# Cross-attention scores and attended products on quarters of the TensorE array, in an otherwise unchanged decoder block

## The chip, the cores and the metric

The kernel runs on one core of a Trainium2 chip. The metric is the device time of one execution in microseconds (us), as the median of several runs. One profiled execution gives the trace; its times count from the start of its span. TensorE is PE in the trace (its weight loads are PEld), VectorE is DVE, ScalarE is ACT, GpSimdE is POOL and SyncE is SP.

## The reference

A decoder layer on x of 16 x 128 x 256 with three sublayers, each behind a layer norm and added to x: self-attention over fixed-point-rounded values (stage A), cross-attention to a context of 16 x 128 x 128 (stage B), and a feed-forward layer with two low-rank experts (stage C). The change lies in stage B, which computes:

```python
def _L0_xattn_ref(q, kv, Wq, Wk, Wv, Wo, bo):
    NUM_HEADS = 16
    HEAD_DIM = 64
    ...
    scale = HEAD_DIM ** (-0.5)
    qh = (q @ Wq).reshape(B, N, NUM_HEADS, HEAD_DIM).transpose(0, 2, 1, 3)
    kh = (kv @ Wk).reshape(B, M, NUM_HEADS, HEAD_DIM).transpose(0, 2, 1, 3)
    vh = (kv @ Wv).reshape(B, M, NUM_HEADS, HEAD_DIM).transpose(0, 2, 1, 3)
    scores = jnp.einsum('bhnd,bhmd->bhnm', qh, kh) * scale
    attn = jax.nn.softmax(scores, axis=-1)
    out = jnp.einsum('bhnm,bhmd->bhnd', attn, vh)
    out = out.transpose(0, 2, 1, 3).reshape(B, N, INNER)
    return out @ Wo + bo
```

## The kernel before

The 16 sequences are worked on in G = 4 groups of GB = 4. Within a group a stage walks over NP = 8 slots; one slot handles one pair of heads, so a slot of stage B covers 4 sequences x 2 heads, and stage B has 32 slots, numbered n = 8g + s. Every engine runs its own instruction stream in program order, written out by hand, and the streams meet at semaphores (`wait` before an instruction, `then_inc` behind it).

Projections are split into a high and a low part of the operands (`split3`, three matmuls of type fp32r at L564 to L566). Scores, attended products and transposes are plain f32 matmuls. Each f32 score or attended matmul of the program stands twice in the trace: 8 in a slot are 16 rows there.

One slot n of stage B does on TensorE, in this order (`b_slot`):

- `b_transpose` (L751): 8 transposes of the normalized weights `p_f` of slot n - 3 (LAG = 3), on the whole array.
- `b_block` "q" (6 matmuls of 512 columns) and "v" (6 of 256), then `project` (12 of 256 columns: the attended rows of slot n - 4 times Wo), then `b_block` "k" (3 of 512).
- `b_attend` (L764): values times transposed weights of slot n - 3. Two heads share the array: each takes 64 of its columns and all 128 rows.
- `b_scores` (L776): queries times keys of slot n. Two heads share the array: each takes 64 of its rows and all 128 columns.

In the last slot of a group (s = 7) `normed_T` (8 transposes of the next group's normed rows, L582) stands between the attended products and the scores. In slot s = 0 half of `project` comes ahead of the transposes.

The other engines follow. ACT copies the q block out as `q_sb` (L1096), takes 8 exponentials of the scores of slot n - 1 (L1074) and makes the high part of the attended rows, `oT_hi`, directly from the PSUM bank `o_ps` (L1116). DVE takes the row maxima (L1399), copies the transposed weights (`aT_sb`, L1412), v (L1373) and k (L1390) out of PSUM, inverts the sums (L1445) and makes the low part `oT_lo` (L1454). POOL multiplies the exponentials by the inverted sums (`p_f`, L441).

PSUM has 8 banks: 0 and 1 for the projected output, 2 for q and k in turn (`one_ps`), 3 for v and for the first half of the transposed weights, 4 and 5 for scores, 6 for the second half of the transposed weights, 7 for the attended rows (`o_ps`). Groups 0 and 1 are written out slot by slot; groups 2 and 3 are one hardware loop (`Fori(2, G)`). Behind the 32 slots come three drain slots, which finish the last three attended products while stage C begins.

Of the kernel before, what the change touches and what calls it, by code (L numbers as in the profile page):

```python
# [54 lines left out]
def build(nc, x, ctxT, wqk, wv, wp, b_proj, wB, bo, wiT, wdT, lora_A, lora_AT, lora_BT, top_i, top_v, out):  # L55
# [33 lines left out]
    la0, _, nxt = place("la0", [96, D], F32R, at=nxt)  # L89
    o_sgn = sb("o_sgn", [P, TOK], BF16)  # L90
# [58 lines left out]
    banks = [nc.alloc_psum_tensor(f"bank{i}", [P, 512], F32) for i in range(8)]  # L149
# [5 lines left out]
    one_ps, v_ps = banks[2], banks[3]  # L155
    pT_ps = (banks[3], banks[6])
# [25 lines left out]
    b_pT, b_av, b_ohi, b_olo, b_pj = (sem(n) for n in ("b_pT", "b_av", "b_ohi", "b_olo", "b_pj"))  # L182
    b_z, b_xb, b_x = sem("b_z"), sem("b_xb"), sem("b_x")
# [45 lines left out]
    wo_hi, wo_lo = (w[:, 4:6, :].rearrange("p a (t d) -> p (a t) d", d=D) for w in (wB_hi, wB_lo))  # L229

# [3 lines left out]
    with nc.Block() as block:  # L234
# [325 lines left out]
        def _(pe):  # L560
# [157 lines left out]
            def b_block(g, s, what):  # L718

                if what == "q":  # L720
                    wait(pe, ln_lo, 2 * (G + g) + 2)
                    wait(pe, b_k, NP * g + s)
                    for kt in range(KD):
                        last = split3(one_ps[:, :], [w[kt][:, s * P:(s + 1) * P] for w in (wq_hi, wq_lo)],
                                      [t[:, kt, :] for t in (xnT_hi, xnT_lo)], kt == 0, kt == KD - 1)
                elif what == "k":
                    wait(pe, b_q, NP * g + s + 1)
                    last = split3(one_ps[:, :], [w[:, s * P:(s + 1) * P] for w in (wk_hi, wk_lo)],
                                  [t[:, :] for t in (cT_hi, cT_lo)], True, True)
                else:  # L730
                    wait(pe, b_pT0, NP * g + s - LAG + 1)
# [3 lines left out]
                    for i in range(2):  # L735
                        b = 2 * (s % 2) + i
                        last = split3(v_ps[:, i * QW:(i + 1) * QW], [t[:, b * P:(b + 1) * P] for t in (cT_hi, cT_lo)],
                                      [w[:, col:col + QW] for w in (wvB_hi, wvB_lo)], i == 0, True,
                                      skip_group_check=True)
                last.then_inc(b_blk, 1)  # L740

            def b_transpose(n, half, summed=0):
                wait(pe, b_p, n + 1)
                if isinstance(n, int) and n == 0:
                    wait(pe, a_aT, NP * G)
                wait(pe, b_pT, n)
                for hh in range(2):
                    if hh == 1 and summed:
                        pe.wait_ge(m_sum, summed)
                    for b in range(GB):  # L750
                        last = pe.transpose(pT_ps[hh][:, b * P:(b + 1) * P], p_f[:, half, GB * hh + b, :], ident[:, :])  # L751
                last.then_inc(b_T, 1)

            def b_attend(n, p, v_count):
                wait(pe, b_pT, n + 1)
                wait(pe, b_v, v_count)
                if isinstance(n, int) and n == 0:
                    pe.wait_ge(b_pT0, 1)
                    wait(pe, a_oi, NP * G)
# [32 lines left out]
            def b_slot(g, s, first=False, drain=False, merging=False):  # L792
# [3 lines left out]
                def transposes():  # L796
                    if first and s < LAG:
                        a_transpose(NP * G + s - LAG, (s - LAG) % 2)
                    if lagged:
                        if s == 0:  # L800
                            wait(pe, ln_lo, 2 * (G + g) + 2)
                        if s > 0 and not drain:
                            wait(pe, b_v, NP * g + s)
                        b_transpose(n - LAG, (s - LAG) % 2, s - 3 if merging and s > 3 else 0)
# [18 lines left out]
                if drain:  # L823
                    if s == 0:
                        project((0, 1))
                    transposes()
                    if s == 0:
                        c_low(0, True)
                        project((2, 3))
                    else:  # L830
                        if s < LAG:
                            c_up(0, s - 1)
                        project()
                    attend()
                    return
                if s == 0:
                    if not first:
                        project((0, 1))
# [3 lines left out]
                    if first:  # L842
# [3 lines left out]
                    else:  # L846
                        project((2, 3))
                        b_block(g, s, "k")
                else:
                    transposes()  # L850
                    b_block(g, s, "q")
                    b_block(g, s, "v")
                    project()
                    if merging and s in (3, 4, 5, 6):
                        wait(pe, b_pT, n - LAG + 1)
                        b_merge(s - 3)
                    b_block(g, s, "k")
                attend()
                if s == NP - 1:
                    def free():  # L860
                        wait(pe, b_k, n + 1)
                        wait(pe, b_v, n + 1)
                    normed_T(G + g + 1, free)
                b_scores(g, n, s)
# [5 lines left out]
            with pe.Fori(2, G) as g:  # L870
# [3 lines left out]
            def c_low(g, first):  # L874
                wait(pe, ln_lo, 2 * (2 * G + g) + 2)
                if first:
                    pe.wait_ge(cw_done, 5)
                    pe.wait_ge(b_k, NP * G)
# [73 lines left out]
        def _(act):  # L952
# [109 lines left out]
            def b_slot(g, s, first=False, drain=False, merging=False):  # L1062
# [17 lines left out]
                ahead = 1 <= s <= LAG if first else s == 0 and not drain  # L1080
                if first and s == LAG:
                    act.wait_ge(b_T, 1)
                    wait(act, a_av, NP * G)
                    nc.scalar.copy(aT_sb[:, 0:GB, :].rearrange("p a t -> p (a t)"), pT_ps[0][:, :]).then_inc(b_pT0, 1)
                if not drain:
                    if s == 0 and not first:
                        wait(act, ld_ctx, 16 * (g + 1))
                        wait(act, b_blk, BLOCKS * g)
                        nc.scalar.copy(cT_hi[:, :], cT_raw[:, :]).then_inc(b_chi, 1)
# [6 lines left out]
                    nc.scalar.activation(q_sb[:, s % 2, :], one_ps[:, :], ACT.Copy, scale=-DH ** -0.5).then_inc(b_q, 1)  # L1096
# [11 lines left out]
                if first and s < LAG:  # L1108
                    a_out_sign(NP * G + s - LAG)
                    a_out_high(NP * G + s - LAG)  # L1110
                if lagged:
# [3 lines left out]
                    wait(act, b_pj, n - LAG)  # L1115
                    nc.scalar.copy(oT_hi[:, :], o_ps[:, :]).then_inc(b_ohi, 1)  # L1116
                if s == LAG and not first and not drain:
                    b_y_out(g)
                if s == NP - 1 and not drain:
                    xnT_high(G + g + 1)  # L1120
                if merging and s in (3, 4, 5, 6):
                    merged_high(s - 3)
# [5 lines left out]
            with act.Fori(2, G) as g:  # L1128
# [45 lines left out]
        def _(dve):  # L1174
# [196 lines left out]
            def b_v_rows(g, s):  # L1371
                wait(dve, b_blk, BLOCKS * g + 3 * s + 2)
                V.tensor_copy(v_rows(s), v_ps[:, :].rearrange("p (a c) -> p a c", a=2)).then_inc(b_v, 1)  # L1373
# [10 lines left out]
            def b_k_rows(g, s):  # L1384
# [4 lines left out]
                wait(dve, b_blk, BLOCKS * g + 3 * s + 3)  # L1389
                V.tensor_copy(k_sb[:, s % 2, :], one_ps[:, :]).then_inc(b_k, 1)  # L1390

            def b_slot(g, s, first=False, drain=False, merging=False):
# [8 lines left out]
                if s == 0 and not first and not drain:  # L1401
                    wait(dve, b_chi, g + 1)
                    V.tensor_tensor(cT_lo[:, :], cT_raw[:, :], cT_hi[:, :].bitcast(F32), ALU.subtract).then_inc(b_clo, 1)
                if first and 1 <= s <= LAG:
                    a_out_low(NP * G + s - 1 - LAG)
                if lagged:
# [4 lines left out]
                    for hh in range(1 if first and s == LAG else 0, 2):  # L1411
# [158 lines left out]
```

## Time and profile before

| | us |
|---|---|
| median of 3 runs (lowest to highest) | 642.77 (642.34 to 642.79) |
| the profiled execution: its own time | 642.12 |
| the profiled execution: span of its instructions | 640.3 |
| PE busy in the span | 633.0 (99%) |
| stage B, slots n = 3 to 31, in the trace | 302.94 to 515.97 |

A busy PE in this trace is one with a matmul somewhere between its start and its modelled end. Matmuls overlap each other, so the time that a kind of matmul really costs is read from the distance between starts, not from its duration.

### The profile page before, as it was taken

Reading aid. Unit: us, or ns where it says so; the run is one execution under the profiler, and the core shown is the slowest. Engines: PE = TensorE matmul, PEld = TensorE weight load, DVE = VectorE, ACT = ScalarE, POOL = GpSimd, SP = SyncE. Lnnn points to the kernel's source line nnn. Section 1 sums busy time; section 2 is a strip of 40 time slices with the busy share of each in tenths; the row PEclk is TensorE's granted clock in tenths of the full one; section 3 lists DMA queues with packets and bytes.
Section 4 is the critical chain, followed back from the end, with each engine's and each line's share of the span. In section 5 each row is a group of like instructions: output and inputs, shape, how many; then the busy total and the mean of one; then the engine's idle time right before and its main releaser. Section 6 shows DMA issues by size and latency. Waiting matters only on the chain.

```text
span 640.3 us, 16035 instructions
## 1 busy us (share of the span) xinstructions
PE 633.0 (99%) x5333; PEld 548.3 (86%) x5333; DVE 501.2 (78%) x975; ACT 414.9 (65%) x1458; POOL 346.8 (54%) x742
## 2 busy tenths in 40 slices
PE   8999999999999999999999999999999999999998
PEld 5788888888888888888888888888888888888987
DVE  6888799978998899877777777666667659878765
ACT  4788788888888888887555666565645554434432
POOL 4898376756666666865587675565366433010100
DMA  7954000000000000031100000000000000010010
GB/s 217 383 211 178 1 2 2 2 1 0 0 0 0 0 1 0 16 133 67 48 2 18 1 3 3 16 2 3 1 0 0 0 1 2 1 34 21 12 34 33
DMA packets 10005, 23.14 MB, mean 36 GB/s; under 512 B 1618, under 2 KB 6018, under 8 KB 9058
## 3 DMA queue, kind: packets, MB, share of 16 engines
q1 hardware_dynamic: 7794, 14.63, 6.6%
q0 software_dynamic: 1440, 7.08, 3.1%
q10 hardware_dynamic: 720, 0.79, 0.3%
q8 instruction: 27, 0.44, 0.3%
q14 instruction: 24, 0.20, 0.1%
HBM read 20.40 MB, written 2.10 MB: 35 GB/s over the span
## 4 chain that ended last, share of the span: by engine, by line
PE 92%; POOL 3%; DVE 2%; issue 1%; ACT 1%; DMA 0%; SPq 0%; DVEq 0%; POOLq 0%; ACTq 0%
PE bank L564 21%; PE bank L566 20%; PE bank L565 20%; PE bank L776 5%; PE bank L764 5%; PE bank L751 5%; PE bank L629 5%; PE bank L652 5%; PE bank L618 3%; PE bank L582 2%; PE bank L897 1%; POOL p_int L349 1%; DVE hid L1500 0%; DMA x_sb<-in_x 0%; POOL wv_lo L310 0%
## 5 line engine op out<-in xcount | busy, mean ns | idle before, releaser
L441 POOL TENSOR_SCALAR p_f<-e_sb,rsum 128x128 f32<-128x128 f32 x256 | 90.2, 374 | 83.8 <-DVE rsum L1445 83.4
L349 POOL TENSOR_SCALAR p_int<-e_sb,rsc 128x128 int16<-128x128 f32 x256 | 106.6, 435 | 6.3 <-issue 5.9
L1074 ACT ACTIVATE e_sb<-bank,neg_max 128x128 f32<-128x128 f32 x256 | 90.1, 385 | 4.7 <-DVE neg_max L1399 4.6
L970 ACT ACTIVATE sgn<-bank 128x512 bf16<-128x512 f32 x96 | 54.4, 605 | 33.9 <-PE bank L566 33.9
L985 ACT ACTIVATE e_sb<-si 128x128 f32<-128x128 int16 x256 | 76.1, 314 | 0.2 <-DVE si L1252 0.2
L1230 DVE SCALAR_TENSOR_TENSOR ri<-sgn,bank 128x512 int16<-128x512 bf16 x96 | 63.3, 684 | 12.1 <-ACT sgn L970 10.8
L1096 ACT ACTIVATE q_sb<-bank 128x512 f32<-128x512 f32 x32 | 19.2, 600 | 70.4 <-PE bank L566 70.4
L1074 ACT ACTIVATION_READ_ACCUMULATOR e_sb<-bank,neg_max 128x1 f32 x256 | 57.5, 225 | 0.0
L564 PE MATMUL bank<-xnT_hi,wqk_lo 128*128 128x512 f32 x128 | 53.1, 414 | 1.1 <-DVE ri L1230 0.7
L985 ACT ACTIVATION_READ_ACCUMULATOR e_sb<-si 128x1 f32 x256 | 52.5, 205 | 0.0
L566 PE MATMUL bank<-xnT_hi,wqk_hi 128*128 128x512 f32 x128 | 50.2, 392 | 0.0
L565 PE MATMUL bank<-xnT_lo,wqk_hi 128*128 128x512 f32 x128 | 50.1, 391 | 0.0
L344 POOL TENSOR_TENSOR rsc<-rsum,growth 128x8 f32<-128x8 f32 x32 | 7.4, 232 | 69.8 <-DVE rsum L1286 69.8
L1390 DVE COPY k_sb<-bank 128x512 f32<-128x512 f32 x32 | 22.1, 692 | 27.8 <-PE bank L566 27.7
L1157 ACT CAST oT_hi<-hid 128x512 fp32r<-128x512 f32 x32 | 19.9, 621 | 36.4 <-DVE hid L1500 36.4
L1454 DVE TENSOR_TENSOR oT_lo<-bank,oT_hi 128x512 fp32r<-128x512 f32 x32 | 22.1, 692 | 26.2 <-ACT oT_hi L1116 26.2
L1399 DVE TENSOR_REDUCE neg_max<-bank 128x4 f32<-128x512 f32 x64 | 40.9, 682 | 0.0
L1346 DVE SCALAR_TENSOR_TENSOR si<-s_sgn,bank 128x512 int16<-128x512 bf16 x64 | 40.9, 679 | 0.0
L1412 DVE COPY aT_sb<-bank 128x512 f32<-128x512 f32 x63 | 40.4, 682 | 0.2 <-PE bank L751 0.2
L336 POOL TENSOR_SCALAR veps<-mv 128x4 f32<-128x4 f32 x12 | 3.3, 274 | 64.0 <-DVE mv L1197 63.9
L564 PE MATMUL bank<-wv_hi,xnT_lo 128*128 128x256 f32 x128 | 37.3, 292 | 0.2
L564 PE MATMUL bank<-cw_hi,oT_lo 128*128 128x256 f32 x128 | 36.8, 288 | 0.6 <-DVE oT_lo L1492 0.3
(159 smaller groups left out, 2149.5 us busy)
## 6 DMA issues: line engine op xcount, KB each, us to landing
wB_raw<-in_wB SPq DMA_DIRECT2D x1, 3072.0 KB, 17.6
wB_hi<-in_wB POOLq DMA_DIRECT2D x1, 3072.0 KB, 11.1
wqk_raw<-in_wqk SPq DMA_DIRECT2D x8, 256.0 KB, 8.5
x_sb<-in_x SPq DMA_DIRECT2D x3, 512.0 KB, 16.2
out<-x_sb SPq DMA_DIRECT2D x6, 256.0 KB, 2.2
wqk_hi<-in_wqk POOLq DMA_DIRECT2D x5, 256.0 KB, 7.2
wp_raw<-in_wp SPq DMA_DIRECT2D x1, 1024.0 KB, 13.1
wp_hi<-in_wp POOLq DMA_DIRECT2D x1, 1024.0 KB, 9.1
```

Of the source, the lines that this page charges most:

```text
L349: i = nc.gpsimd.tensor_scalar(p_int[:, half, t, :], e_sb[:, half, t, :], rsc[:, half, t:t + 1], -0.5, ALU.mult, ALU.add)
L441: i = nc.gpsimd.tensor_scalar(p_f[:, half, t, :], e_sb[:, half, t, :], rsum[:, half, t:t + 1], 0.0, ALU.mult, ALU.add)
L564: pe.matmul(out_, wl, mh, start=first, stop=False, **kw)
L565: pe.matmul(out_, wh, ml, start=False, stop=False, **kw)
L566: return pe.matmul(out_, wh, mh, start=False, stop=last, **kw)
L970: nc.scalar.activation(sgn[:, m % 2, :], proj_ps[m % 2][:, :], ACT.Sign).then_inc(a_sgn, 1)
L985: last = nc.scalar.activation(e_sb[:, half, t, :], si[:, i, j * P:(j + 1) * P], ACT.Exp, scale=1.0 / FIX, accum_out=sums[:, t:t + 1])
L1074: last = nc.scalar.activation(e_sb[:, (s - 1) % 2, t, :], s_ps[hh][:, (t % 4) * P:(t % 4 + 1) * P], ACT.Exp, bias=neg_max[:, t:t + 1], sca ...
L1230: V.scalar_tensor_tensor(ri[:, m % 2, :], sgn[:, m % 2, :], -0.5, proj_ps[m % 2][:, :], ALU.mult, ALU.add).then_inc(a_ri, 1)
L1346: V.scalar_tensor_tensor(si[:, i, :], s_sgn[:, i, :], -0.5, s_ps[i][:, :], ALU.mult, ALU.add).then_inc(a_si, 1)
L1399: V.tensor_reduce(neg_max[:, half], s_ps[hh][:, :].rearrange("p (a t) -> p a t", a=GB), AX, ALU.min).then_inc(b_mx, 1)
L1412: V.tensor_copy(aT_sb[:, GB * hh:GB * hh + GB, :].rearrange("p a t -> p (a t)"), pT_ps[hh][:, :]).then_inc((b_pT0, b_pT)[hh], 1)
```

## The change

All cross slots from n = 3 on (`opens_b` names the three that keep the old form) use the array in four quarters of 64 rows x 64 columns for scores and attended products.

- Scores: instead of 8 matmuls of 64 rows x 128 columns there are 16 of 64 x 64; the 128 queries of a head are halved over the two column halves.
- Attended products: instead of 8 matmuls of 128 rows x 64 columns there are 16 of 64 x 64; the 128 keys are halved over the two row halves, and the two halves of a sum are accumulated in PSUM. They are made in two steps of 8, `b_half` between them; in a step the two row halves write to different banks, and in the second step they change banks.
- A slot is now: transposes, q, k, v, `project` (whole), in s = 7 `normed_T`, then the first attended step, scores, second attended step. Slot 0 opens with the transposes as well.
- Banks: the attended rows lie in two banks, 6 and 7, half of each (`o_pair`). The q block is written to bank 7 and the k block to bank 6, so a slot's q block waits until ACT has copied the attended rows of the slot before to `o_raw` in SBUF (`b_raw`, a new copy of 128 x 512 a slot). `oT_hi` and `oT_lo` are made from `o_raw`. v shares bank 2 with the first half of the transposed weights.
- DVE copies k ahead of v, makes `oT_lo` one slot later (behind the `aT_sb` copies), and does the layer-norm pieces (`between`) behind the inversion of the sums. ACT takes the first four exponentials ahead of the q copy in all slots; the copy out of the attended rows is last in a slot. The split of the next group's context (`cT_hi`, `cT_lo`) moves from slot 0 to slot 7 of the group before.
- The loop over groups 2 and 3 is written out on PE, ACT and DVE.

```diff
-    banks = [nc.alloc_psum_tensor(f"bank{i}", [P, 512], F32) for i in range(8)]
+    banks = [nc.alloc_psum_tensor(f"bank{i}", [P, 512], F32) for i in range(6)]
+    pair = nc.alloc_psum_tensor("pair", [P, 1024], F32)
+    banks += [pair[:, 0:512], pair[:, 512:1024]]
+    o_pair = pair[:, :].rearrange("p (a f) -> p a f", a=2)[:, :, 0:TOK // 2]
...
-    one_ps, v_ps = banks[2], banks[3]
-    pT_ps = (banks[3], banks[6])
+    q_ps, k_ps, v_ps = banks[7], banks[6], banks[2]
+    pT_ps = (banks[2], banks[3])
...
                 if what == "q":
+                    out_ = first_qk_ps if opens_b(g, s) else q_ps
                     wait(pe, ln_lo, 2 * (G + g) + 2)
-                    wait(pe, b_k, NP * g + s)
+                    if opens_b(g, s):
+                        wait(pe, b_k, n)
+                    else:
+                        wait(pe, b_raw, n - LAG)
...
+            def b_attend_quarters(n, p, v_count, step):
+
+                if step == 0:
+                    wait(pe, b_pT, n + 1)
+                    wait(pe, b_v, v_count)
+                    wait(pe, b_q, n + LAG + 1)
+                    wait(pe, b_k, n + LAG + 1)
+                else:
+                    wait(pe, b_half, n + 1)
+                for b in range(2):
+                    for keys in range(2):
+                        side = keys ^ step
+                        for hh in range(2):
+                            h0 = (2 * p + hh) * DH
+                            at = slice(keys * DH, (keys + 1) * DH)
+                            last = pe.matmul(o_pair[hh * DH:(hh + 1) * DH, side, b * P:(b + 1) * P],
+                                             v_sb[at, 2 * side + b, h0:h0 + DH], aT_sb[at, GB * hh + 2 * side + b, :],
+                                             start=step == 0 and b == 0, stop=step == 1, skip_group_check=True)
+                last.then_inc((b_half, b_av)[step], 1)
+
+            def b_scores_quarters(n, s):
+                wait(pe, b_q, n + 1)
+                wait(pe, b_k, n + 1)
+                wait(pe, b_e, n)
+                for b in range(GB):
+                    for rows in range(2):
+                        for hh in range(2):
+                            at = b * P + rows * DH
+                            last = pe.matmul(s_ps[hh][rows * DH:(rows + 1) * DH, b * P:(b + 1) * P],
+                                             q_sb[hh * DH:(hh + 1) * DH, s % 2, at:at + DH],
+                                             k_sb[hh * DH:(hh + 1) * DH, s % 2, b * P:(b + 1) * P],
+                                             start=True, stop=True)
+                            if b == GB - 1 and rows == 1:
+                                last.then_inc(b_S, 1)
...
+                transposes()
+                b_block(g, s, "q")
+                b_block(g, s, "k")
+                b_block(g, s, "v")
...
+                project()
                 if s == NP - 1:
                     def free():
-                        wait(pe, b_k, n + 1)
                         wait(pe, b_v, n + 1)
+                        wait(pe, b_pT, n - LAG + 1)
                     normed_T(G + g + 1, free)
...
+                b_attend_quarters(n - LAG, p, v_count, 0)
+                b_scores_quarters(n, s)
+                b_attend_quarters(n - LAG, p, v_count, 1)
...
-            with pe.Fori(2, G) as g:
+            for g in range(2, G):
...
+                        wait(act, b_olo, n - LAG)
+                        nc.scalar.copy(o_raw[:, :].rearrange("p (a f) -> p a f", a=2), o_pair).then_inc(b_raw, 1)
+                        wait(act, b_pj, n - LAG)
+                        wait(act, b_raw, n - LAG + 1)
+                        nc.scalar.copy(oT_hi[:, :], o_raw[:, :]).then_inc(b_ohi, 1)
...
+            def low_rows(n, attended):
+                wait(dve, b_ohi, n + 1)
+                V.tensor_tensor(oT_lo[:, :], attended[:, :], oT_hi[:, :].bitcast(F32), ALU.subtract).then_inc(b_olo, 1)
```

On PE, the end of one ordinary slot and the start of the next in the program before: the last of `project`, the k block (three rows into `cT`), attended products, scores, and then the next slot's transposes and q block.

```order
L565 MATMUL bank<-wB_lo,oT_hi 128x256
L566 MATMUL bank<-wB_hi,oT_hi 128x256
L209 REGISTER_ALU
L564 MATMUL bank<-cT_hi,wB_lo 128x512
L565 MATMUL bank<-cT_lo,wB_hi 128x512
L566 MATMUL bank<-cT_hi,wB_hi 128x512
L764 MATMUL bank<-aT_sb,v_sb 64x128 x8
L776 MATMUL bank<-k_sb,q_sb 128x128 x8
L751 MATMUL bank<-ident,p_f 128x128 x8
L564 MATMUL bank<-xnT_hi,wB_lo 128x512
```

The same place in the changed program. The shapes are those of the written PSUM tile, rows by columns.

```order
L577 MATMUL bank<-wB_lo,oT_hi 128x256
L578 MATMUL bank<-wB_hi,oT_hi 128x256
L806 MATMUL pair<-aT_sb,v_sb 64x128 x8
L819 MATMUL bank<-k_sb,q_sb 64x128 x16
L806 MATMUL pair<-aT_sb,v_sb 64x128 x8
L788 MATMUL bank<-ident,p_f 128x128 x8
L576 MATMUL pair<-xnT_hi,wB_lo 128x512
```

The k block has moved up behind the q block, the scores stand inside the attended products, and the attended products and the scores are 16 matmuls each.

On ACT, one slot of the loop before: the q copy, the exponentials, the attended rows.

```order
L1096 ACTIVATE q_sb<-bank 128x512
L209 REGISTER_ALU
L1074 ACTIVATE e_sb,sums<-bank,neg_max 128x128 x8
L1116 CAST oT_hi<-bank 128x512
L209 ISA
```

And one slot of the changed program, from the attended rows of one slot to those of the next.

```order
L1189 COPY o_raw<-pair 128x512
L1192 CAST oT_hi<-o_raw 128x512
L1140 ACTIVATE e_sb,sums<-bank,neg_max 128x128 x4
L1154 ACTIVATE q_sb<-pair 128x512
L1140 ACTIVATE e_sb,sums<-bank,neg_max 128x128 x4
L1189 COPY o_raw<-pair 128x512
```

A copy per slot is added, and the q copy stands between the two halves of the exponentials.

## Rows read from the trace of the kernel before

**Rows 1.** Page, part 1: busy us (share of the span) and count, by engine.

```profile
PE 633.0 (99%) x5333; PEld 548.3 (86%) x5333; DVE 501.2 (78%) x975; ACT 414.9 (65%) x1458; POOL 346.8 (54%) x742
```

**Rows 2.** Busy time by engine in stage B's slots 3 to 31.

```profile
core 0: us, PE busy (x) PEld busy (x) DVE busy (x) ACT busy (x) POOL busy (x), PEclk, DMA share, GB/s
302.94:515.97 213.03, 213.03 (x1931) 183.55 (x1930) 150.88 (x288) 122.46 (x525) 129.30 (x304) 1.00 0.03 7
```

**Rows 3.** Timeline of weight loads, one ordinary slot: start, us, what, count, [idle before].

```profile
402.01 0.85 PEld L764 LDWEIGHTS bank<-aT_sb,v_sb 128*64 128x64 f32 x16 [0.36 <-issue]
403.03 0.97 PEld L776 LDWEIGHTS bank<-k_sb,q_sb 64*128 64x128 f32 x16 [0.17 <-issue]
404.12 0.86 PEld L751 LDWEIGHTS bank<-ident,p_f 128*128 128x128 f32 x8
404.95 0.19 PEld L564 LDWEIGHTS bank<-xnT_hi,wB_lo 128*128 128x128 f32 x1
...
406.38 0.19 PEld L564 LDWEIGHTS bank<-wB_hi,cT_lo 128*128 128x128 f32 x1 [0.20 <-DVE aT_sb L1412]
...
407.08 0.19 PEld L564 LDWEIGHTS bank<-wB_hi,oT_lo 128*128 128x128 f32 x1
...
408.52 0.19 PEld L564 LDWEIGHTS bank<-cT_hi,wB_lo 128*128 128x128 f32 x1
...
409.43 0.20 PEld L764 LDWEIGHTS bank<-aT_sb,v_sb 128*64 128x64 f32 x4 [0.36 <-issue]
```

**Rows 4.** Weight loads inside those two groups: later parts of the timeline, and durations.

```profile
402.18 0.68 PEld L764 LDWEIGHTS bank<-aT_sb,v_sb 128*64 128x64 f32 x11
...
403.25 0.75 PEld L776 LDWEIGHTS bank<-k_sb,q_sb 64*128 64x128 f32 x12
...
L764 PEld LDWEIGHTS bank<-aT_sb,v_sb x16: 133/137/137, 402.0 to 402.7; 128*64 128x64 f32 x16
...
L776 PEld LDWEIGHTS bank<-k_sb,q_sb x16: 183/188/188, 403.0 to 403.8; 64*128 64x128 f32 x16
```

**Rows 5.** Timeline of weight loads, the last slot of a group.

```profile
393.52 0.85 PEld L764 LDWEIGHTS bank<-aT_sb,v_sb 128*64 128x64 f32 x16 [0.36 <-issue]
394.54 0.85 PEld L582 LDWEIGHTS bank<-ident,xn 128*128 128x128 f32 x8 [0.17 <-issue]
395.57 0.97 PEld L776 LDWEIGHTS bank<-k_sb,q_sb 64*128 64x128 f32 x16 [0.17 <-issue]
396.66 0.19 PEld L564 LDWEIGHTS bank<-wB_hi,oT_lo 128*128 128x128 f32 x1
```

**Rows 6.** Timelines of PE, ACT and DVE: last matmuls of a group, and followers.

```profile
410.24 0.28 PE L764 MATMUL bank<-aT_sb,v_sb 128*64 128x128 f32 x2
...
403.92 0.28 PE L776 MATMUL bank<-k_sb,q_sb 64*128 64x128 f32 x2
404.12 0.33 PE L751 MATMUL bank<-ident,p_f 128*128 128x128 f32 x1
...
410.57 0.59 ACT L1116 CAST oT_hi<-bank 128x512 fp32r<-128x512 f32 x1 [0.52 <-PE bank L764]
...
405.64 1.28 DVE L1412 COPY aT_sb<-bank 128x512 f32<-128x512 f32 x2
```

**Rows 7.** Timeline of ACT in one slot: q copy, and the last exponential's sum.

```profile
406.65 0.60 ACT L1096 ACTIVATE q_sb<-bank 128x512 f32<-128x512 f32 x1 [2.84 <-PE bank L566]
...
409.80 0.25 ACT L1074 ACTIVATION_READ_ACCUMULATOR e_sb<-bank,neg_max 128x1 f32 x1
```

**Rows 8.** Timelines of weight loads: scores in written-out slots, then in looped slots.

```profile
311.32 0.97 PEld L776 LDWEIGHTS bank<-k_sb,q_sb 64*128 64x128 f32 x16 [0.17 <-issue]
...
318.71 0.19 PEld L776 LDWEIGHTS bank<-k_sb,q_sb 64*128 64x128 f32 x2 [0.17 <-issue]
...
470.65 0.97 PEld L776 LDWEIGHTS bank<-k_sb,q_sb 64*128 64x128 f32 x16 [0.17 <-issue]
...
478.03 0.19 PEld L776 LDWEIGHTS bank<-k_sb,q_sb 64*128 64x128 f32 x2 [0.17 <-issue]
```

More of the change, by code:

```diff
@@ L796, in transposes @@
                 def transposes():
-                    if first and s < LAG:
+                    if opens_b(g, s):
                         a_transpose(NP * G + s - LAG, (s - LAG) % 2)
[L799 to L804, printed above, removed]
+                    elif lagged:
+                        b_transpose(g, s, drain, merging)
                 def project(batches=range(GB)):
@@ L1078, in exps @@
                         last.then_inc(b_e, 1)
[L1080 to L1084, printed above, removed]
+                ahead = not (first and s == 0) and not drain
                 if not drain:
[L1086 to L1089, printed above, removed]
                     if ahead:
@@ L1110, in b_slot @@
                     a_out_high(NP * G + s - LAG)
+                if s == LAG and not first and not drain:
+                    b_y_out(g)
+                if merging and s in (3, 4, 5, 6):
+                    merged_high(s - 3)
+                if s == NP - 1 and not drain:
+                    if g < G - 1:
+                        act.wait_ge(ld_ctx, 16 * (g + 2))
+                        act.wait_ge(b_blk, BLOCKS * (g + 1))
+                        nc.scalar.copy(cT_hi[:, :], cT_raw[:, :]).then_inc(b_chi, 1)
+                    xnT_high(G + g + 1)
                 if lagged:
@@ L1127, in _ @@
                 b_slot(1, s, merging=True)
-            with act.Fori(2, G) as g:
+            for g in range(2, G):
                 for s in range(NP):
@@ L1400, in b_slot @@
                                         ALU.min).then_inc(b_mx, 1)
[L1401 to L1404, printed above, removed]
+                if first and 1 <= s < LAG:
                     a_out_low(NP * G + s - 1 - LAG)
+                if drain and s == 0:
+                    low_rows(n - LAG - 1, o_raw)
                 if lagged:
@@ L1416, in b_slot, with values @@
                         c_expert0(0, up, up)
-                if not drain:
+                def values():
                     if first:
@@ L1445, in b_slot @@
                     V.reciprocal(rsum[:, (s - 1) % 2, :], sums[:, :]).then_inc(b_rs, 1)
+                if not opens_b(g, s) and not drain:
+                    if merging and s in (3, 4, 5, 6):
+                        merged_sum(s - 3)
+                    between()
                 if first and s < LAG:
@@ L1463, in _ @@
                 b_slot(1, s, merging=True)
-            with dve.Fori(2, G) as g:
+            for g in range(2, G):
                 for s in range(NP):
```

151 lines of the change are left out of this document (88 added, 63 removed).

## The prediction

> **What bounds the kernel now.** I read the page first, then busy time by stage, then the timeline of one slot. The page says PE 99% [rows 1]; in the stretch of stage B that the change touches PE is busy for 213.03 of 213.03 us, while ACT, DVE and POOL have 122, 151 and 129 us of work in it, at full granted clock [rows 2]. So TensorE sets the time, and the question is what a slot costs there. The timeline of weight loads gives it by distances between starts [rows 3]: attended products from 402.01 to 403.03 (1.02 us), scores to 404.12 (1.09), transposes to 404.95 (0.83), q to 406.38 (1.43), v to 407.08 (0.70), `project` to 408.52 (1.44), k and its end to 409.43 (0.91), a slot of 7.42.
>
> Inside the two groups that the change rewrites, matmuls already run two at a time. From 402.18 on there are 11 loads of attended products, one and then five pairs; less the last load's own 137 ns the 0.68 us are five steps of 0.109 us. Scores give six pairs, (0.75 - 0.188) / 5 = 0.112 a step [rows 4]. Eight steps make 0.87 of the 1.02 us and 0.90 of the 1.09. The rest, 0.15 and 0.19 us, is dead. It lies where the way the array is divided changes: before 402.01 and 403.03 the loads sit idle for 0.36 and 0.17 us with no releaser but "issue", whereas between two blocks on the whole array the next load simply follows (408.52 comes 0.12 behind the one before) [rows 3]. In these places the array seems to run empty before the first load in the new division, and that load is not hidden.
>
> **The change, part by part.**
>
> *Quarters.* The same products in 16 + 16 matmuls instead of 8 + 8, each a quarter of the array instead of a half. If four run together, a step holds four trace matmuls, and attended products and scores are again 8 steps each: no arithmetic is saved. What the step then lasts no row of before shows. Halves side by side in columns step at 0.109, halves by rows at 0.112 [rows 4]; quarters are both, so I take 0.112 and keep 0.109 and 0.115 (once more the 0.003 that the row split costs) as ends. A page of the Trainium skill speaks against it: "TensorE: Matmul & The Clock Gate", Part 3, gives about 4 ns of issue for each further tile that runs along. By that, an estimate, two more tiles make a step 0.120 instead of 0.112, 16 x 0.008 x 29 = 3.7 us dearer in all and the median 641.9 instead of 638.2. The two halves by columns, at 0.109, show no sign of it, so I don't take it.
>
> *Divisions.* Before, a slot goes whole, columns, rows, whole; now whole, quarters, whole. I keep the attended products' 0.15 for entering and leaving, and the scores' 0.19 goes. A slot's attended products and scores then take 16 x 0.112 + 0.15 = 1.94 us against 1.02 + 1.09 = 2.11: 0.17 saved. In the last slot of a group `normed_T` stands between them today, with one more change of division: 393.52 to 396.66 is 3.14 us [rows 5]. Now its 8 transposes follow `project` on the whole array, 8 x 0.109 = 0.87, and 0.87 + 1.94 = 2.81 saves 0.33. There are 29 changed slots (n = 3 to 31), 4 of them last of a group: 25 x 0.17 + 4 x 0.33 = 5.6 us saved. With steps of 0.109 a slot saves 0.22 (7.0 in all), with 0.115 it saves 0.12 (4.1).
>
> *The new wait: `b_raw`.* The q block writes to the bank in which the attended rows of the slot before stand, and waits for ACT's copy of them. Behind it in PE's order stand k, v, `project` and all the rest of the slot. Today ACT starts on attended rows 0.33 us after their last matmuls start (410.24 to 410.57) and takes 0.59 [rows 6]; handing over to a weight load costs about 0.05 (the first of the two `aT_sb` copies, 1.28 / 2 = 0.64 behind 405.64, and the load that it releases at 406.38 [rows 3, 6], 0.10 at most). So the q block may load 0.33 + 0.59 + 0.05 to 0.10 = 0.97 to 1.02 us behind the last attended matmul. Without a wait it would load behind the transposes: 0.20 from the last matmul in the old division to the first transpose (403.92 to 404.12 [rows 6]) and 0.83 for the transposes, 1.03. The transposes just cover it. For the two-bank read, of which there is no row, I take 0.02 us a slot in 28 slots (n = 4 to 31), 0.6 us, between 0 and 0.10 (2.8).
>
> *The rest of ACT and DVE.* ACT must be free when the attended products end. From its first copy on it has: the copy to 0.92, `oT_hi` to about 1.5, four exponentials, q, four exponentials. q copy and eight exponentials span 406.65 to 410.05, 3.4 us [rows 7], so it ends near 5.0 in a slot of 7.2. The q copy would be done near 3.6; the attended products ask for it at 0.20 + 0.83 + 1.43 + 0.7 + 0.7 + 1.44 = 5.3. In the last slot of a group three more casts of 0.6 fit as well, since `normed_T` comes 1.9 us ahead of the end. The 29 new copies of 0.59 are 17 us on top of ACT's 122 of 213 [rows 2]. DVE has the same operations in another order, and its `oT_lo` a slot later is asked for only at `project`, 4 us into the slot. All this is hidden by PE's slot; if that cover were gone ACT would cost at most its own copy, 0.59 a slot.
>
> *Drain.* In the first drain slot the second half of the transposes goes to bank 6 and must wait for `b_raw`, at 1.0, where it would start 0.20 + 0.83 / 2 = 0.6 behind the attended rows: 0.4 us, once.
>
> *Written-out loop.* Scores follow scores after 7.39 us in written-out slots and after 7.38 in looped ones [rows 8]: the loop costs nothing today, and the written-out code shows no wait for code. I cost it at nothing. The three opening slots are unchanged.
>
> *Sum.* 642.12 (the profiled execution) - 5.6 + 0.6 + 0.4 = 637.5. The median of the runs is 0.65 above that execution, so 638.2 as median. The ends: -7.0 + 0.4 gives 636.2; -4.1 + 2.8 + 0.4 gives 641.9.
>
> **Rivals.**
>
> *Only two at a time.* If hardware can't overlap four quarters, or can't issue faster than today (one trace matmul per 0.055 us, half a step [rows 4]), 64 trace matmuls take 3.5 us, and with 0.15 it is 3.67 against 2.11. 25 x 1.56 + 4 x (0.87 + 3.67 - 3.14) = 44.6 us more, with the costs above 45.6: 688. For it: no row shows more than two together. Against it: column halves and row halves each overlap fully, and the program gives the two row halves different banks. It decides from a step of 0.123 on, where the saving is gone (16 x 0.123 + 0.15 = 2.11).
>
> *The array runs empty inside the quarters too.* Attended products to scores and back are two more joints. If each has a gap like today's (0.17, the mean of 0.15 and 0.19), a slot takes 16 x 0.112 + 3 x 0.17 = 2.30: 25 x 0.19 + 4 x 0.03 + 1.0 = 5.9 slower, 648.7. That is also how the change would not do what it says. For it: the loads' idle time is only named "issue", and `b_half` is a new wait of PE for itself. Against it: 0.9 us of scores lie between the two steps, more than the 0.33 after which ACT is free to start on attended rows today, and no gap stands between blocks of one division.
>
> *The way back is late.* If the two-bank copy or ACT's turn makes `b_raw` 0.3 us later than I have it, all but the cover of about 0.06 is paid in 28 slots: 6.7 us, 642.12 - 5.6 + 0.4 + 6.7 = 643.6, as median 644.3. It eats the whole gain from 0.25 late on. For it: the margin is thin. Against it: ACT should be idle for 2 us when the rows come.
>
> **How the numbers follow.** About 0.2% (1.3 us) is what a measurement of this kernel can tell from no change. The forecast has 0.66, its own range 636 to 642 (0.62 faster, 0.04 within 0.2%); the late way back 0.12 (0.04 within, 0.08 slower); two at a time 0.09 and the empty array 0.09, both slower; 0.04 for what I don't see (half faster, half no change). That makes 0.64 faster, 0.10 the same, 0.26 slower. The range of 635 to 644.5 takes in the forecast, the late way back and a little below for the small waits of the v block that vanish (0.03 us a slot are seen in some slots), and leaves out the two dear rivals.
>
> **What the new profile would show.** Ordinary slots of 7.2 us instead of 7.38 to 7.42; attended step, scores and second step as one stretch of about 1.8 us with four loads close together per 0.11 us, and idle loads ("issue") at its two ends alone; the q block's first load right behind the transposes, not "ACT o_raw" as releaser; PE still at 99% or more, with some 930 more matmuls; ACT idle before `o_raw`. The prediction is wrong if steps last 0.12 or more, if the loads idle between attended products and scores, or if PE waits for `o_raw`.

## The result: 641.03 us, a third of the gain forecast

| | before | changed |
|---|---|---|
| median of 20 runs each (lowest to highest), us | 642.67 (642.32 to 643.15) | 641.03 (638.42 to 642.37) |
| ratio of the medians, 95% interval | | 0.9974 [0.9964, 0.9984] |
| profiled execution: its own time, and its span, us | 642.12, 640.3 | 640.28, 638.1 |

The changed kernel is faster by 1.6 us, a little over the 0.2% that can be told from no change, where 4.6 was forecast. Its runs also don't lie together as those of before do. They fall in three groups: 2 at 638.4 to 638.5, 8 at 640.0 to 640.5 (the profiled one among them), and 10 at 641.6 to 642.4; in the last group alone the mean granted clock of TensorE is 0.997 instead of 1.0.

The page's first part of the changed kernel answers to [rows 1]:

```profile
PE 627.1 (98%) x6261; PEld 551.3 (86%) x6261; DVE 513.1 (80%) x976; ACT 429.5 (67%) x1486; POOL 351.9 (55%) x742
```

PE has 928 more matmuls and 5.9 us less busy time, but the span fell by 2.2 only: PE is now idle for 11.0 us instead of 7.3. DVE is busy for 12 us more with one more instruction. PE's idle time, and a part of DVE's 12 us, lead to the cause.

First the part that the change rewrote. The weight loads of the slot that answers to [rows 3] (start, us, what, count, [idle before]):

```profile
401.55 0.42 PEld L806 LDWEIGHTS pair<-aT_sb,v_sb 64*64 64x64 f32 x16
401.93 0.92 PEld L819 LDWEIGHTS bank<-k_sb,q_sb 64*64 64x64 f32 x32
402.81 0.48 PEld L806 LDWEIGHTS pair<-aT_sb,v_sb 64*64 64x64 f32 x16
403.46 0.86 PEld L788 LDWEIGHTS bank<-ident,p_f 128*128 128x128 f32 x8 [0.17 <-issue]
404.30 0.19 PEld L576 LDWEIGHTS pair<-xnT_hi,wB_lo 128*128 128x128 f32 x1
```

From the first attended load to the transposes it is 1.91 us, where it was 2.11. There is no idle time inside, and one of 0.17 behind. PE's matmuls of the same stretch, and ACT's copy of the attended rows, which answers to [rows 6, 7]:

```profile
401.55 0.67 PE L806 MATMUL pair<-aT_sb,v_sb 64*64 64x128 f32 x16
402.04 1.05 PE L819 MATMUL bank<-k_sb,q_sb 64*64 64x128 f32 x32
402.92 0.62 PE L806 MATMUL pair<-aT_sb,v_sb 64*64 64x128 f32 x16
403.46 1.09 PE L788 MATMUL bank<-ident,p_f 128*128 128x128 f32 x8
```

```profile
403.60 0.59 ACT L1189 COPY o_raw<-pair 128x512 f32<-128x512 f32 x1 [2.58 <-PE pair L806]
```

The 32 score rows take 402.92 - 402.04 = 0.88 us, eight steps of four at 0.110. ACT has been idle for 2.58 us when the attended rows are complete, and the q block's first load at 404.30 follows the transposes without a gap.

So an ordinary slot got shorter, as forecast. The distance between the first transposes of one slot and the next, in us, from n = 3 on (the last two are drain slots):

```text
before   7.38 7.38 7.39 7.38 9.23 6.60 7.39 7.38 7.63 7.62 7.61 7.62 9.21 6.64 7.42 7.38
changed  7.15 7.16 7.16 7.16 8.04 7.16 7.35 7.17 7.38 7.39 7.39 9.76 8.04 7.16 7.15 7.16
before   7.37 7.38 7.39 7.38 9.23 6.65 7.42 7.38 7.37 7.38 7.39 7.38 9.23 4.09 4.87
changed  7.76 7.16 7.16 7.16 8.04 7.16 7.16 7.16 7.75 7.16 7.85 7.16 8.04 5.27 4.87
```

Ordinary slots are 7.16. (The four of 7.6 before and 7.4 now hold one more product each.) Five slots stand out: 7.35, 9.76, 7.76, 7.75 and 7.85. The view of waits says for what PE waits in the last four of them, and in the first drain slot (engine, line, what it waits for, us in total, times, longest):

```profile
PE bank L576 <- DVE oT_lo L1464: 3.2, 4, 2.1
...
PE pair L788 <- ACT o_raw L1189: 0.2, 1, 0.2
```

Not for `o_raw`, the new wait that I had worried about (once, 0.2 us, in the drain), but for `oT_lo`, the low part of the attended rows, which DVE makes and `project` reads. Before, this row was not in the list. The rows of `oT_lo` in the changed kernel, and then in the kernel before, say why (instructions, ns min/median/max):

```profile
L1464 DVE TENSOR_TENSOR oT_lo<-o_raw,oT_hi x29: 680/681/3315, 307.5 to 516.0; 128x512 fp32r<-128x512 f32 x29
```

```profile
L1454 DVE TENSOR_TENSOR oT_lo<-bank,oT_hi x32: 691/692/692, 304.7 to 532.5; 128x512 fp32r<-128x512 f32 x32
```

Before, `oT_lo` was the PSUM bank less `oT_hi`, and each of 32 took 0.69 us. Now it is `o_raw` less `oT_hi`, both in SBUF: most take 0.68, six take 1.25 to 3.31, and these six lie in the five long slots (1.43 in the one of 7.35) and in one of 7.17, where the delay cost 0.01. The one of 3.31, with PE's wait for it, and what POOL does meanwhile:

```profile
381.36 3.31 DVE L1464 TENSOR_TENSOR oT_lo<-o_raw,oT_hi 128x512 fp32r<-128x512 f32 x1
384.60 0.68 DVE L1460 COPY k_sb<-pair 128x512 f32<-128x512 f32 x1
...
384.73 0.38 PE L576 MATMUL bank<-wB_hi,oT_lo 128*128 128x256 f32 x1 [2.11 <-DVE oT_lo L1464]
```

```profile
381.34 1.43 POOL L475 TENSOR_TENSOR x_sb<-x_sb,raw_b 128x256 f32<-128x256 f32 x2
382.73 1.40 POOL L322 TENSOR_TENSOR cw_lo<-cw_raw,cw_hi 128x256 fp32r<-128x256 f32 x2
```

POOL runs four operations with two SBUF operands each, from 381.34 to 384.13, and is no slower than elsewhere (0.70 each). `oT_lo` begins 0.02 us behind the first of them and ends 0.54 behind the last. In another long slot it is the same: 1.83 us at 420.11 beside a string of POOL's (operations that follow each other without a gap) that begins at 418.56 and lasts 2.83. That became the theory: DVE's subtraction of two SBUF operands is kept out while POOL's operations run, and `project` pays. The Trainium skill's "SBUF — State Buffer", "SBUF: two separate sides", states such a thing: a DVE instruction with two SBUF inputs needs a pair of ports that GpSimd also uses, and whichever starts first keeps the other out for its whole instruction. The trace agrees on who blocks whom, with `oT_lo` starting 0.02 us behind; here it stays out over all four of POOL's instructions, not one.

### The profile page after: what moved, and what is told of

It reads as the page before. It is cut to its first block, busy times and chain, and to the rows that moved or that the text cites. A ratio compares the mean times of both kernels' runs of the same rounds, so it can differ in the third digit from the quotient of the medians.

```text
span 638.1 us, 17839 instructions
## 1 busy us (share of the span) xinstructions
PE 627.1 (98%) x6261; PEld 551.3 (86%) x6261; DVE 513.1 (80%) x976; ACT 429.5 (67%) x1486; POOL 351.9 (55%) x742
## 4 chain that ended last, share of the span: by engine, by line
PE 88%; DVE 5%; POOL 3%; issue 2%; ACT 1%; DMA 0%; SPq 0%; DVEq 0%; POOLq 0%; ACTq 0%
PE bank L576 17%; PE bank L577 16%; PE bank L578 16%; PE pair L641 5%; PE bank L664 5%; PE pair L806 5%; PE bank L788 5%; PE bank L819 4%; PE pair L576 4%; PE pair L577 4%; PE pair L578 4%; PE pair L630 3%; PE bank L594 1%; DVE oT_lo L1464 1%; POOL p_int L361 1%
## 5 line engine op out<-in xcount | busy, mean ns | idle before, releaser
L453 POOL TENSOR_SCALAR p_f<-e_sb,rsum 128x128 f32<-128x128 f32 x256 | 93.5, 385 | 67.7 <-DVE rsum L1530 67.4
L1189 ACT COPY o_raw<-pair 128x512 f32<-128x512 f32 x29 | 17.0, 585 | 61.2 <-PE pair L806 61.2
L1140 ACT ACTIVATION_READ_ACCUMULATOR e_sb<-bank,neg_max 128x1 f32 x256 | 56.1, 219 | 0.0
L576 PE MATMUL bank<-wB_hi,oT_lo 128*128 128x256 f32 x128 | 36.7, 287 | 3.2 <-DVE oT_lo L1464 3.2
L664 PE MATMUL bank<-k_sb,q_sb 64*128 64x128 f32 x512 | 37.2, 285 | 0.4 <-DVE k_sb L1305 0.4
```

Of the source, the lines that this page charges most:

```text
L453: i = nc.gpsimd.tensor_scalar(p_f[:, half, t, :], e_sb[:, half, t, :], rsum[:, half, t:t + 1], 0.0, ALU.mult, ALU.add)
L576: pe.matmul(out_, wl, mh, start=first, stop=False, **kw)
L664: last = pe.matmul(s_ps[hh][:, b * P:(b + 1) * P], q_sb[hh * DH:(hh + 1) * DH, s % 2, b * P:(b + 1) * P], k_sb[hh * DH:(hh + 1) * DH, s % ...
L1140: last = nc.scalar.activation(e_sb[:, (s - 1) % 2, t, :], s_ps[hh][:, (t % 4) * P:(t % 4 + 1) * P], ACT.Exp, bias=neg_max[:, t:t + 1], sca ...
```

## Experiments

### POOL's work behind `oT_lo`, and `oT_lo` from PSUM

The first keeps the changed kernel and makes POOL start those strings, in groups 1 to 3, only when `oT_lo` is done:

```diff
                 if merging and s in (4, 5, 6, 7):
+                    wait(pool, b_olo, NP * g + s - 3)
                     merged_low(s - 4)
                 if not (first and s == 0):
                     b_weights(NP * g + s - 1, (s - 1) % 2)
+                if not first and s in (0, 1, 2, 4, 5):
+                    wait(pool, b_olo, NP * g + s - 2)
```

> The changed kernel, with POOL's larger additions and subtractions (bias and rows added to x, low parts of the feed-forward weights) held back in stage B's groups 1 to 3 until DVE has made the slot's oT_lo. Theory A: in the changed kernel the subtraction oT_lo, which now has both operands in SBUF, stands still while POOL runs such operations, and project waits for it. Then oT_lo takes 0.68 us in all 29 slots, PE waits for oT_lo 0 instead of 3.2 us, the 9.76 us slot is 7.4, and the time is about 4.3 us below the profiled run of the changed kernel, near 636; the lower mean clock of some of its runs goes too, since it follows PE's 2.1 us wait. Rival B: oT_lo is late because DVE has too much ahead of it in those slots; then waiting POOL changes nothing, 640 to 641. Rival C, on the clock alone: the quarters themselves lower it in some runs; then half of the runs still show 0.997.

The second leaves POOL alone and gives DVE one operand from PSUM, from a bank of the projected output. It leaves out the right value of the low part (and adds a wait for `project`); what differs for DVE's operation is where that operand lies:

```diff
                 wait(dve, b_ohi, n + 1)
+                if attended is o_raw:
+                    wait(dve, b_pj, n)
+                    attended = y_ps[0]
                 V.tensor_tensor(oT_lo[:, :], attended[:, :], oT_hi[:, :].bitcast(F32), ALU.subtract).then_inc(b_olo, 1)
```

> The changed kernel, but oT_lo is subtracted from a PSUM bank (the projected output's) instead of from o_raw, so that one of its operands lies in PSUM as in the kernel before; the low part of the attended rows is therefore not the reference's. POOL's order is untouched. Theory A (two SBUF operands are what stands still): oT_lo takes 0.69 us in every slot, no PE wait for it, near 636. Rival B (DVE's order or load): the stretched slots stay, 640 to 641.

Measured: 635.92 us (635.90 to 636.11), ratio 0.9893 [0.9877, 0.9908], and 636.44 (636.10 to 637.07), 0.9903 [0.9888, 0.9918]; before was 642.83 beside them. In both every ordinary slot is 7.15 to 7.17, no slot is long, PE never waits for this `oT_lo`, and the clock is 1.0 in all runs. DVE's busy time in the first is 508.4 us, so 4.7 of the 12 us more were these collisions. All its `oT_lo` of the changed slots:

```profile
L1467 DVE TENSOR_TENSOR oT_lo<-o_raw,oT_hi x29: 677/682/765, 307.7 to 511.7; 128x512 fp32r<-128x512 f32 x29
```

The second, in the slot that was 9.76, DVE and then POOL:

```profile
380.97 0.68 DVE L1467 TENSOR_TENSOR oT_lo<-bank,oT_hi 128x512 fp32r<-128x512 f32 x1
```

```profile
380.96 1.44 POOL L475 TENSOR_TENSOR x_sb<-x_sb,raw_b 128x256 f32<-128x256 f32 x2
382.36 1.43 POOL L322 TENSOR_TENSOR cw_lo<-cw_raw,cw_hi 128x256 fp32r<-128x256 f32 x2
```

The same four POOL operations begin 0.01 us ahead of the same subtraction, and it takes 0.68 instead of 3.31. So it is the second SBUF operand and POOL together, and not the new order of DVE's work by itself. The first experiment is also the version that beats both kernels; POOL has room for its waits, since no PE wait takes their place.

### Halves in the new order, and the loop

On top of the version with POOL's waits, attended products and scores go back to half arrays, in the new banks and order. And, as a run of its own, the kernel before, with the loop over groups 2 and 3 written out (three times `Fori(2, G)` replaced by `range(2, G)`).

```diff
-                b_attend_quarters(n - LAG, p, v_count, 0)
-                b_scores_quarters(n, s)
-                b_attend_quarters(n - LAG, p, v_count, 1)
+                wait(pe, b_pT, n - LAG + 1)
...
+                for b in range(GB):
+                    for hh in range(2):
+                        h0 = (2 * p + hh) * DH
+                        last = pe.matmul(o_pair[hh * DH:(hh + 1) * DH, b // 2, (b % 2) * P:(b % 2 + 1) * P],
+                                         v_sb[:, b, h0:h0 + DH], aT_sb[:, GB * hh + b, :], start=True, stop=True)
+                last.then_inc(b_av, 1)
+                b_scores(g, n, s)
```

> As e1, but attended products and scores on halves of the array as before (8 and 8 matmuls, attended then scores), in the changed kernel's order, banks and copies. Theory: the saving comes from one change of the array's division less. Then each of the 29 slots is 0.22 us longer than in e1 (7.38 instead of 7.16), 6.4 us in all, near 642.5. Rival: the new order and banks bring the gain and quarters nothing; then it equals e1.

> The kernel before, with only its stage B loop over groups 2 and 3 written out on PE, ACT and DVE. The prediction costs this at nothing: within 0.2% of the kernel before (641.5 to 644), slots of 7.38 us. Rival: code that is written out must be fetched, and slots of groups 2 and 3 get longer; or loop handling fell away and it is over 1 us faster.

Measured: 641.77 (641.34 to 642.07), 0.9982 [0.9973, 0.9991], and 642.64 (642.45 to 643.52), 0.9999 [0.9990, 1.0008]. The halves' slot has its 0.17 of idle between the two groups again, and 404.16 - 402.05 = 2.11 us from attended products to transposes:

```profile
402.05 0.85 PEld L938 LDWEIGHTS pair<-aT_sb,v_sb 128*64 128x64 f32 x16
403.07 0.97 PEld L849 LDWEIGHTS bank<-k_sb,q_sb 64*128 64x128 f32 x16 [0.17 <-issue]
404.16 0.42 PEld L791 LDWEIGHTS bank<-ident,p_f 128*128 128x128 f32 x4
```

Quarters against halves are thus 641.77 - 635.92 = 5.85 us in 29 slots, 0.20 each, which is 2.11 - 1.91. The rest of the change, order and banks, is worth with POOL's waits the 1.1 us between 642.83 and 641.77, and the written-out loop nothing.

### One collision at a time

The two waits on POOL apart: only that in front of `merged_low`, which stands in the slot of 9.76, and only the other one, in the other groups.

```diff
                 if merging and s in (4, 5, 6, 7):
+                    wait(pool, b_olo, NP * g + s - 3)
                     merged_low(s - 4)
```

> The changed kernel with POOL's merged_low behind DVE's oT_lo (in slots 4 to 7 of the merging group), and nothing else. Theory (DVE's subtraction of two SBUF operands is kept out by POOL's tensor_tensor work): of the four long slots the one of 9.76 us becomes 7.38, so 2.4 us less than the profiled 640.28: 637.9, and the three slots of 7.75 to 7.85 stay. If the runs at a mean clock of 0.997 come from PE's wait of 2.1 us in that slot, no run here shows that clock and all lie within 1 us. Rival (the clock falls for another reason, the quarters or the short waits): part of the runs at 0.997 and 1.9 us longer, some 639.8.

```diff
+                if not first and not merging and s in (0, 1, 2, 4, 5):
+                    wait(pool, b_olo, NP * g + s - 2)
```

> The changed kernel with POOL's b_add_bias and b_add_rows behind oT_lo in the other groups, and nothing else. Theory: the three slots of 7.75 to 7.85 us become 7.16 (1.9 us less in all), the slot of 9.76 stays: 638.4 where the clock stays at 1.0. POOL's first operation stands 0.02 us ahead of oT_lo there, so single runs may fall the other way and lack the 1.9 us (some 636.4), and runs after the wait of 2.1 us may show 0.997 and some 640.3: three groups, as in the changed kernel, each 1.9 us lower. Rival (clock by the short waits): no run at 0.997.

Measured: 638.89 (638.65 to 638.99), 0.9940 [0.9923, 0.9956], four runs at clock 1.0; and 638.27, 0.9939 [0.9922, 0.9956], whose four runs are 636.34, 638.13, 638.40 and, at 0.997, 639.89. The first is 1.0 us above what was expected: the slot of 9.76 became 7.75 and not 7.38, since `b_add_rows` (L475), which that edit doesn't hold back, still keeps `oT_lo` there for 1.28 us, the other long slots are 0.16 dearer in all, and stage B begins 0.45 later. The second shows the three groups, each some 2 us lower. Its profile was taken in the run of 636.34, where the slot of 9.76 is 7.75 as well though nothing was changed there. So in that slot the kernel has two outcomes.

### What decides the groups

Two further profiled executions of the changed kernel, with no edit, and a version that makes POOL's string in that slot longer by two operations, whose result is not used:

```diff
+    spare = sb("spare", [P, TOK], F32R)
...
                 lo, raw, hi = (w[:, kt, cols].rearrange("p a f -> p (a f)") for w in (cw_lo, cw_raw, cw_hi))
+                if c == 2:
+                    minus_high(spare, raw, hi, TOK)
                 i = minus_high(lo, raw, hi, TOK)
```

> The changed kernel, another profiled execution. Theory: the string of POOL's tensor_tensor work and the long oT_lo stand in the same slot. If this execution shows a mean clock of 0.997 (half of its runs did), the granted clock is below 1 only behind PE's wait of 2.1 us, for some 3.8 us, and costs 1.9 us there: 641.6 to 642.4. If it is one of 638.4, oT_lo comes ahead of POOL in that slot and PE does not wait. Rival: the low clock lies elsewhere.

> The changed kernel with two more of POOL's tensor_tensor operations, 0.70 us each, in the slot of 9.76 us, ahead of merged_low (their result is not used). Theory (oT_lo cannot pass while POOL's operations follow one another): that oT_lo lasts 3.32 + 1.40 = 4.7 us, PE waits 2.1 + 1.4 = 3.5 us for it, the slot is 11.15 and the other slots are as they were: 641.7 at a mean clock of 1.0. If the wait is what lowers the clock in some runs, those runs are at 0.997 or less and some 1.9 us higher, 643.6, and the profile, if taken in one, shows the granted clock below 1 behind that wait. Rival (oT_lo is slow for a reason of its own, or gets its turn between two POOL operations): 3.3 us as before, 640.3. Rival on the clock (it falls elsewhere): low only at another place.

> The changed kernel, a third profiled execution, for the clock alone: at a mean of 1.0 it takes 640.3 and PE's wait of 2.1 us is there with the clock granted in full behind it; at 0.997 it takes 641.6 to 642.4, and by the theory the granted clock is below 1 for some 3.8 us behind that wait. Rival: below 1 at another place, or PE waits longer instead.

The two executions were 640.26 at clock 1.0, alike to the first in every slot, and 642.25 at 0.997. In the latter, stretches around PE's wait (busy time of PE and the others, then PEclk, the granted clock):

```profile
382.50:385.00 2.50, 0.42 (x3) 0.10 (x1) 2.50 (x2) 1.03 (x6) 1.98 (x3) 1.00 0.00 0
385.00:388.00 3.00, 2.92 (x16) 2.70 (x17) 2.60 (x7) 0.62 (x1) 1.43 (x4) 0.51 0.00 0
388.00:392.00 4.00, 4.00 (x78) 3.65 (x78) 2.09 (x4) 1.70 (x5) 2.96 (x7) 0.94 0.00 0
...
385.08 0.58 PE L576 MATMUL bank<-wB_hi,oT_lo 128*128 128x256 f32 x1 [2.16 <-DVE oT_lo L1464]
```

PE stands still for 2.16 us, and when it starts again the clock is granted at half, 1.2 instead of 2.4 GHz, for some 3.4 us; nowhere else in this execution is it lowered while PE works. The slot takes 11.27 us instead of 9.76. That is the third group: the wait costs 2.1 us and then, in some executions, 1.5 more by the clock. (The whole execution is 2.0 us longer; 0.5 of it are small differences elsewhere.) Across all runs the 0.997 came only in kernels in which this long wait can occur (11 of 22 runs of the changed kernel, 1 of 4 with the other wait alone, and 2 of 10 with the longer string below, one of them at 0.995), never in the kernel before or in the six other versions, where it is 0.999 or 1.0. Why the same wait lowers the clock in one execution and not in the next, no trace here tells.

The longer string missed its expectation: 638.64 in the median, where 641.7 or 643.6 was expected. Eight of ten runs lie at 638.37 to 639.05 and two at 643.36 and 644.47 (0.997 and 0.995). The profile, of one of the eight, shows DVE, then POOL:

```profile
381.53 1.28 DVE L1467 TENSOR_TENSOR oT_lo<-o_raw,oT_hi 128x512 fp32r<-128x512 f32 x1
```

```profile
381.52 1.88 POOL L476 TENSOR_TENSOR x_sb<-x_sb,raw_b 128x256 f32<-128x256 f32 x2
383.37 1.43 POOL L323 TENSOR_TENSOR spare<-cw_raw,cw_hi 128x256 fp32r<-128x256 f32 x2
```

Here `oT_lo` got its turn behind the first of POOL's operations: it took 1.28 us, and POOL's second waited for it (1.88 for two instead of 1.43). Then the length of the string behind is of no matter. So the rival, that DVE may get a turn between two operations, holds in most runs of this version, and, judged by their time alone, in the two runs of the changed kernel at 638.4 to 638.5. The two dear runs are 3.1 and 4.2 us above the 640.3 of the blocked execution; the 1.4 of the string and the 1.5 of the clock together are 2.9, near the first. No profile of either was taken. In the changed kernel `oT_lo` begins 0.02 us behind POOL in two blocked executions and less than 0.01 in the third; here, where it got its turn, it is less than 0.01 as well. So these beginnings alone do not decide who goes next. What does stays open.

### Scores last

On top of both waits, the two attended steps one behind the other and the scores after them:

```diff
                 b_attend_quarters(n - LAG, p, v_count, 0)
-                b_scores_quarters(n, s)
                 b_attend_quarters(n - LAG, p, v_count, 1)
+                b_scores_quarters(n, s)
```

> The version with both waits (635.92), but the two attended steps one behind the other and the scores last. The second step waits for the first (b_half), and nothing stands between them. If that wait is what the interleaving hides: last matmul of the first step 0.28 us and a handover of 0.05 to 0.10 instead of a next load after 0.055, so 0.27 to 0.33 us a slot in 29 slots, 8 to 9.5 us: 644 to 645.5. Rival (TensorE works its queue in order and the wait costs no more than a joint): 635.9 to 637.

Measured: 645.09 (644.44 to 645.17), 1.0034 [1.0022, 1.0045], 9.2 us above the interleaved version; a slot is 7.47 instead of 7.16. The second step now waits for the first:

```profile
403.70 0.42 PEld L809 LDWEIGHTS pair<-aT_sb,v_sb 64*64 64x64 f32 x16
404.45 0.42 PEld L809 LDWEIGHTS pair<-aT_sb,v_sb 64*64 64x64 f32 x16 [0.33 <-PE pair L809]
404.83 0.92 PEld L822 LDWEIGHTS bank<-k_sb,q_sb 64*64 64x64 f32 x32
```

29 x 0.31 = 9.0. The change from 2.11 to 1.91 us is there only because 0.9 us of scores cover that wait.

## Why the prediction missed, by its own steps

**Quarters: right.** Four run together, at 0.109 to 0.110 a step, nearest to the lower end of 0.109 to 0.115; "two at a time" fell. By the rule from "TensorE: Matmul & The Clock Gate", Part 3, of the Trainium skill (about 4 ns for each further tile), the step would have been, as an estimate, 0.120 and the block 16 x 0.120 + 0.15 = 2.07; it is 1.91, so that rule did not show here.

**Divisions: right.** No idle inside the block, one of 0.17 behind it; 1.91 us where 1.94 was forecast. That the joints inside stay free hangs on the scores in between, as the last experiment priced.

**The size of the saving: too small.** 0.22 to 0.23 a slot, not 0.17: 0.20 from the block, and about 0.02 from outside it. In the version without collisions (the first experiment) the 22 ordinary slots that don't follow a group's last give 5.0 us, the three pairs of a group's last slot with its follower 0.63 to 0.68 each, 2.0, and the last slot with the drain 0.02. That is 7.0 in all, with `b_raw` and the drain paid; the forecast's 5.6 less its 0.6 and 0.4 for these was 4.6.

**`b_raw`: right that the transposes cover it.** 0.6 (0 to 2.8) was forecast, no slot pays anything. "The way back is late" fell. In the first drain slot the second half of the transposes waits for it, as forecast: that slot takes 5.27 us, and 4.88 with halves, where the attended rows are complete before the scores. That is 0.39, where 0.4 was forecast.

**The loop: right,** worth nothing.

**The step that failed** is that on DVE: "DVE has the same operations in another order, and its `oT_lo` a slot later is asked for only at `project`, 4 us into the slot. All this is hidden by PE's slot". They are not the same operations, and no term of the sum stood for a longer `oT_lo`. One operand of it moved from PSUM to SBUF, and with two SBUF operands it is held up by POOL: 3.31 us instead of 0.68. Against the version without collisions the slots lose 0.19 + 2.37 + 0.60 + 0.60 + 0.69 = 4.5 us of the 7.0, and 2.5 are left, which the spans show as 2.2 (stage B also begins 0.3 later). In half of the runs the clock takes about 1.5 more. That 641.03 still lies among the times that the forecast allowed is luck: a saving 2.4 larger than forecast made up for half of what the collisions cost. The numbers also answer the cover: `oT_lo` begins 1.26 us before `project` is ready for it (381.36 against 384.73 - 2.11 = 382.62). "4 us into the slot" was when it is asked for, not how much time it has; 0.68 fits there, 1.8 and 3.3 don't.

The profile of before held the sign. Stage A's `oT_lo` also subtracts two SBUF operands, and its line there is:

```profile
L1281 DVE TENSOR_TENSOR oT_lo<-oi,oT_hi x32: 684/693/1134, 37.5 to 299.2; 128x512 fp32r<-128x512 int16 x32
```

The maximum of 1.13 us beside a median of 0.69 was to be read next to L1454 with its 691/692/692; the long one, at 54.19, begins 0.16 us behind one of POOL's subtractions (0.74 us). My list of what would prove me wrong named steps, idle loads and `o_raw`, all on PE, and only the 0.2 us of `o_raw` in the drain came. Of what the new profile would show, PE's 99% failed: it is 98%.

## What to carry to other kernels

Where an edit changes where an operand lies, the operation is a new one: look in the trace for one with the same kinds of operands and read its longest duration, not its median, and which engine was busy then. A wait on the bounding engine that lies beside another may be free only while something stands in between, so price both orders. And when the runs of a kernel fall in groups, a profile of each is wanted: here the two slower groups differ in one slot, and the fastest is known by its time and by profiles of edited versions alone.

## What was not expected of the hardware

- A DVE subtraction of 128 x 512 with two SBUF operands takes 0.68 us when POOL is held back, and 1.25 to 3.3 us where strings of POOL's operations on SBUF hold it up, which keep their 0.70 each in the blocked case; with one operand from PSUM it takes 0.68 beside the same POOL operations. It may be kept out over four POOL operations, or go in behind the first.
- An idle time of PE of 2.16 us in the middle of dense work was followed by some 3.4 us at 1.2 GHz in one profiled execution, and idle times of 2.11 us were not in two others; behind the waits of 0.3 to 0.5 us later in the same executions the clock stayed at 2.4 GHz.
- DVE's `xn`, with one tensor operand in SBUF, seems to be held up too, though no run changed what stands beside it: two of it took 1.75 us in the kernel before, beside two of POOL's operations, where two take 0.73 at 437.53. Its slot took 7.62 like its neighbours.

```profile
376.94 1.75 DVE L1204 TENSOR_SCALAR xn<-x_sb,mv,rstd 128x256 f32<-128x256 f32 x2
```

```profile
376.76 1.45 POOL L310 TENSOR_TENSOR cw_lo<-cw_raw,cw_hi 128x256 fp32r<-128x256 f32 x2
```
